# Order of one pass of a six-layer attention stage: second score piece in one, value products early

## The chip, the cores and the metric

The kernel runs on one core of one Trainium2 chip. The metric is the device time of one execution in microseconds (us). TensorE (PE), VectorE (DVE), ScalarE (ACT), GpSimd (POOL) and the queue of SyncE (SP), which only starts DMAs here, run at the same time and are held together by semaphores alone.

## The reference

The input is x, 16 sequences of 256 tokens with 128 channels. Four blocks follow one another, each with a residual and a layernorm: a state-space scan, a mixture of experts, a second scan, and six layers of windowed attention with a gated feed-forward. The change is in the last block only:

```
for i in range(6):
    x = attn_layer(shift_tokens(x), Wqkv[i], q_scale[i], k_scale[i], Wo[i]) + x
    x = ffn_layer(shift_tokens(x), ln_g[i], ln_b[i], W1[i], b1[i], W2[i], b2[i]) + x
# attn_layer: 16 heads of 64; q, k: l2norm, scale, rotary; windows of 32 queries on 64 keys
#   softmax(8 * q k^T + mask) v, then @ Wo
# ffn_layer: layernorm, @ W1, a * gelu(gate), @ W2
```

All of it is float32.

## The kernel before

`transformer_phase` holds the six layers. Its unit of work n is one sequence in one layer, so there are 96. A loop unrolled in Python, `for A, R, B, Dn, C, F in passes()`, writes 101 passes. In pass m five neighbouring units are in work at different stages: A = m is projected to q and k, R = m-1 is turned (transposed) and gets its values, B = m-2 gets its scores and its softmax, Dn = m-3 is attended and multiplied by Wo, C = m-4 goes through the feed-forward, and F, in the last 16 units only, gets the last layernorm. The order inside a pass is written out by hand, once for each engine. An engine works through its list strictly in order, and waits at a step until the semaphores of the steps that it names have been reached. Which step waits for which is written at the step's head.

The steps of TensorE in a pass before, in order: `scores(B,0,0)`, `scores(B,0,1)`, `project(A,0)`, `back(C)`, `values(R,0)` to `values(R,2)`, `scores(B,1,0)`, `project(A,1)`, `turn` 0a and 0b, `scores(B,1,1)`, `normed(C)`, `turn` 1b and 1a, `hidden(C,0)`, `values(R,3)`, `project(A,2)`, `hidden(C,1)`, `attend` parts 0 and 1, `turn` 3a, `hidden(C,2)`, `attend` parts 2 and 3, `last(F)`, `project(A,3)`, `turn` 2a and 2b, `combine(Dn)`, `turn` 3b, `contract(C)`.

A call of `scores` makes 64 small products (of half a head group, on a 64x32 piece of the array; the trace records each float32 product twice, so a whole group shows as 128 records and a half as 64) on the tile pS, into which ScalarE has copied the mask (`masked`, L1569). VectorE then takes the maximum (mx, L1409) and subtracts it (su, L1413), and pS is free for the next group. pS is half of the tile pW, in which `attend` gathers; so `attend` waits, beside four other semaphores, for su of the second group:

```
e.wait_ge(v_tt.sem, v_tt.at("tt", 2 * n + 1))
if n + 1 < NP:
    e.wait_ge(v_s.sem, v_s.at("su", 2 * n + 3))
```

`project(A,u)` (L1737) writes the one tile pQ. ScalarE squares it (`square`, L1586), VectorE multiplies it by cosines (L1441) and by sines (tile m, L1451), and only after the sines may `project(A,u+1)` start. GpSimd adds the two (`rotary_add`, L1319) and scales the sum by the norm (`unit_scale`, L1311); then `turn` (L1786) transposes it and ScalarE's `turned` (L1616) carries it to qT or kT. `turn` and `values` (L1800) share two banks of PSUM, pM0 and the last quarter of pW. The list MOVES says which uses which, in turns, and the step waits (`free`) until ScalarE has emptied the bank of the one before (`values`, L1623, or `turned`). `back(C)` (L1812) transposes what a DMA (ys<-XT) has brought after `attention_add` (L1470) of that unit; `statistics`, `root`, `normal` (L1485) and `normed` follow; `hidden` on TensorE is L1835, on VectorE L1496; `contract` is L1845, and `ffn_add` (L1504) ends the unit. In the first 15 passes `take` (L1701) transposes one more sequence behind `project(A,0)`, through a bank of pM, and ScalarE's `taken` (L1552) copies it.

Of the kernel before, what the change touches and what calls it, by code (L numbers as in the profile page):

```python
# [1133 lines left out]
def transformer_phase(nc, I, X, ident, out, layers):  # L1134
    ctx, sb, ps = tools(nc)
# [4 lines left out]
    HG = N // 2  # L1140
    LIFT = 16
    GROUPS = 2 * NW
    MOVES = "v0 v1 v2 t0a t0b t1b t1a v3 t3a t2a t2b t3b".split()
    side = {m: i % 2 for i, m in enumerate(MOVES)}
    with ctx:
        XT = sb("XT", [P, NSEQ, L])
# [29 lines left out]
        ve = sb("ve", [P, T])  # L1176
        yr = sb("yr", [P, T])
        yh = sb("yh", [P, T])
        xh = sb("xh", [P, T, D])
# [34 lines left out]
        g_h = Steps(ctx, nc, "pool_h", "h")  # L1214
        a_rt = Steps(ctx, nc, "act_rt", "ln y")
        g_nt = Steps(ctx, nc, "pool_nt", "yy hyy hyyc y")
        g_add, g_rn = Steps(ctx, nc, "pool_add", "add"), Steps(ctx, nc, "pool_rn", "0 1 3 2")
        p_tr, a_tr = Steps(ctx, nc, "pe_tr", "0a 0b 1b 1a 3a 2a 2b 3b"), Steps(ctx, nc, "act_tr", "0a 0b 1b 1a 3a 2b 2a 3b")
        p_v, a_v = Steps(ctx, nc, "pe_v", "0 1 2 3"), Steps(ctx, nc, "act_v", "0 1 2 3")
        p_s, v_s = Steps(ctx, nc, "pe_s", "s"), Steps(ctx, nc, "dve_s", "mx su")  # L1220
        a_ex, v_r = Steps(ctx, nc, "act_ex", "ex"), Steps(ctx, nc, "dve_r", "sm rc")
# [1 line left out]
        p_pv, a_ov = Steps(ctx, nc, "pe_pv", "pv"), Steps(ctx, nc, "act_ov", "1 0")  # L1223
        p_wo, v_wo = Steps(ctx, nc, "pe_wo", "wo"), Steps(ctx, nc, "dve_wo", "xa")
        p_c = Steps(ctx, nc, "pe_c", "back xn h1 h2 h3 w2")
        v_c = Steps(ctx, nc, "dve_c", "bn*2 ag*2 ve xh*2 hid0 hid1 hid2 add")
        g_c = Steps(ctx, nc, "pool_c", "rs")
        a_c = Steps(ctx, nc, "act_c", "xn ge0 ge1 ge2")
        p_f, g_f = Steps(ctx, nc, "pe_f", "tr"), Steps(ctx, nc, "pool_f", "ve rs my sh")
# [9 lines left out]
        def starts(n):  # L1239
            return n % NSEQ == 0  # L1240
# [51 lines left out]
        def _(e):  # L1292
# [9 lines left out]
            def unit_scale(n, u):  # L1302
                if n is None:
                    return
                j = 4 * n + u
                b, c = n + u // 2, (u + 2) % 4 * HEADS
                if u in (0, 3):
                    e.wait_ge(g_nt.sem, g_nt.at("y", b))
                e.wait_ge(g_add.sem, g_add.at("add", j))
                r = heads(rot[j % RING][:, :])  # L1310
                e.tensor_tensor(r, r, rn[b % 2][:, c:c + HEADS].unsqueeze(2).to_broadcast([P, HEADS, HD]), ALU.mult)\  # L1311
                    .then_inc(g_rn.sem, 1)
# [30 lines left out]
            def by_sum(n, g):  # L1343
                if n is None:
                    return
                e.wait_ge(v_r.sem, v_r.at("rc", 2 * n + g))
                ev = E[g][:, :].rearrange("p (w k) -> p w k", k=KEYS)
                e.tensor_tensor(ev, ev, rc[:, g, :].unsqueeze(2).to_broadcast([P, GROUPS, KEYS]), ALU.mult).then_inc(g_no.sem, 1)  # L1348
# [20 lines left out]
                e.tensor_scalar(fsh[:, :], fmy[:, :], -1.0, None, ALU.mult).then_inc(g_f.sem, 1)  # L1369
            for A, R, B, Dn, C, F in passes():  # L1370
                K = A if A is not None else NP if R == NP - 1 else None
                unit_scale(R, 0)
                unit_scale(R, 1)
                root(C)
                rotary_add(A, 0)
                norms_half(K)
                newton(K)
                unit_scale(R, 3)
                rotary_add(A, 1)
                unit_scale(R, 2)  # L1380
                rotary_add(A, 2)
                by_sum(B, 0)
                last_root(F)
                by_sum(B, 1)
                rotary_add(A, 3)

        @block.vector
        def _(e):
# [99 lines left out]
            def hidden(n, j):  # L1488
                if n is None:
                    return  # L1490
                if j == 0:
                    e.wait_ge(a_c.sem, a_c.at("ge2", n))
                elif j == 1:
                    e.wait_ge(p_c.sem, p_c.at("h3", n))
                a = 0 if j == 1 else L
                e.scalar_tensor_tensor(hh[:, j, :], pC[:, a:a + L], vec[:, n // NSEQ, 2 + j:3 + j], hh[:, j, :], ALU.add, ALU.mult)\  # L1496
                    .then_inc(v_c.sem, 1)
# [21 lines left out]
            for A, R, B, Dn, C, F in passes():  # L1519
                tables(A)  # L1520
                less_max(B, 0)
                cosines(A, 0)
                sines(A, 0)
                statistics(C)
                squares(A, 0)
                normal(C)
                squares(A, 1)
                cosines(A, 1)
                sines(A, 1)
                less_max(B, 1)  # L1530
                cosines(A, 2)
                hidden(C, 0)
                squares(A, 2)
                hidden(C, 1)
                sines(A, 2)
                hidden(C, 2)
                sums(B, 0)
                last_stats(F)
                sums(B, 1)
                squares(A, 3)  # L1540
                cosines(A, 3)
                probs(B, 0)
                attention_add(Dn)
                sines(A, 3)
                ffn_add(C)
                probs(B, 1)

        @block.scalar
        def _(e):
# [103 lines left out]
            for A, R, B, Dn, C, F in passes():  # L1653
                K = A if A is not None else NP if R == NP - 1 else None
                nxt = B + 1 if B is not None else 0 if A == 1 else None
                square(A, 0)
                values(R, 0)
                masked(B, 1)
                values(R, 1)
                values(R, 2)  # L1660
                square(A, 1)
                turned(R, "0a")
                turned(R, "0b")
                affine(C)
                turned(R, "1b")
                norm_log(K)
                norm_root(K)
                gelu(C, 0)
                gelu(C, 1)
                values(R, 3)  # L1670
                square(A, 2)
                gelu(C, 2)
                turned(R, "1a")
                exponents_again(C)
                exponent(B, 0)
                exponent(B, 1)
                turned(R, "3a")
                heads_out(Dn, 1)
                heads_out(Dn, 0)
                square(A, 3)  # L1680
                turned(R, "2b")
                masked(nxt, 0)
                turned(R, "2a")
                last_normal(F)
                turned(R, "3b")

        @block.tensor
        def _(e):
# [149 lines left out]
            def contract(n):  # L1838
                if n is None:
                    return  # L1840
                if starts(n):
                    e.wait_ge(w2_l, 16 * (n // NSEQ + 1))
                e.wait_ge(v_c.sem, v_c.at("hid2", n))
                for j in range(HC):
                    x = e.matmul(pC[:, 0:L], w2[:, j, :], hh[:, j, :], start=j == 0, stop=j == HC - 1)  # L1845
                x.then_inc(p_c.sem, 1)
# [11 lines left out]
            for A, R, B, Dn, C, F in passes():  # L1858
                scores(B, 0, 0)
                scores(B, 0, 1)  # L1860
                project(A, 0)
                back(C)
                values(R, 0)
                values(R, 1)
                values(R, 2)
                scores(B, 1, 0)
                project(A, 1)
                turn(R, "0a")
                turn(R, "0b")
                scores(B, 1, 1)  # L1870
                normed(C)
                turn(R, "1b")
                turn(R, "1a")
                hidden(C, 0)
                values(R, 3)
                project(A, 2)
                hidden(C, 1)
                attend(Dn, 0)
# [98 lines left out]
```

## Time and profile before

| what | value |
|---|---|
| median of 3 runs (lowest, highest) | 3939.89 us (3938.02, 3940.27) |
| the profiled execution, its span | 3942.75 us, 3940.9 us |
| PE busy | 3737.1 us, 95% |
| DVE busy | 3061.3 us, 78% |
| POOL busy | 2371.1 us, 60% |
| ACT busy | 2196.2 us, 56% |
| mean granted clock of PE | 0.981 |

Busy shares are those of the whole span; the attention stage begins near 950 us and fills the rest. In it PE is busy nearly all the time. Its products are pipelined, so a product's end overlaps the start of the next: where time is counted below, it is counted from start to start.

### The profile page before, as it was taken

What the parts mean: (1) busy time and instruction counts of PE and PEld (TensorE: products, weight loads), DVE (VectorE), ACT (ScalarE), POOL (GpSimd) and SP (SyncE); (2) the same over time, 40 slices, a digit from 0 to 9 for tenths busy, and PEclk for the clock granted to TensorE, in tenths of its full rate; (3) what the DMA queues carried; (4) which work ended last, traced back from release to release, by engine and by line L of the source; (5) the groups of instructions that cost most, each with busy time, mean ns of one, the idle gap of its engine ahead of it and who ended that gap; (6) DMA issues with size and microseconds to landing.
All of it is one profiled execution on the core that took longest, in us unless ns stands there. A gap on an engine that the chain in (4) does not pass through costs nothing.

```text
span 3940.9 us, 149191 instructions
## 1 busy us (share of the span) xinstructions
PE 3737.1 (95%) x67429; PEld 2620.1 (66%) x67429; DVE 3061.3 (78%) x5081; ACT 2196.2 (56%) x3295; POOL 2371.1 (60%) x1692
## 2 busy tenths in 40 slices
PE   5999999977899999999999999999999999999996
PEld 3777777654566666666666666676666666666664
DVE  5434443455788898899899899899998999999993
ACT  3111111143566776677667667666776676677764
POOL 2001100005677777777777777777777777778772
PEclk8999999998899999999999999999999999999997
DMA  4111111100000010000100001000000000100000
GB/s 167 44 44 63 45 44 43 44 1 5 8 12 12 11 27 25 11 11 11 29 23 11 11 14 27 22 13 12 16 22 25 11 11 16 30 19 15 15 16 13
DMA packets 50655, 98.35 MB, mean 25 GB/s; under 512 B 11611, under 2 KB 40678, under 8 KB 45542
## 3 DMA queue, kind: packets, MB, share of 16 engines
q1 hardware_dynamic: 49286, 88.42, 7.1%
q8 instruction: 532, 8.72, 0.9%
q14 instruction: 101, 0.83, 0.1%
q10 hardware_dynamic: 736, 0.40, 0.0%
HBM read 61.25 MB, written 2.36 MB: 16 GB/s over the span
## 4 chain that ended last, share of the span: by engine, by line
PE 69%; DVE 3%; issue 2%; ACT 1%; POOL 1%; DMA 0%; SPq 0%; DVEq 0%; POOLq 0%; ACTq 0%
PE pQ L1737 18%; PE pW L1775 8%; PE pW L1760 7%; PE pW L1719 7%; PE pC L1835 7%; PE pM L1786 4%; PE pM L1800 4%; PE pW L1800 4%; PE pW L1786 4%; PE pC L1845 3%; PE pC L1820 1%; DVE m L1451 1%; PE pC L1812 0%; DVE rot L1441 0%; POOL rot L1319 0%
## 5 line engine op out<-in xcount | busy, mean ns | idle before, releaser
L1319 POOL TENSOR_TENSOR rot<-rot,m 128x1024 f32<-128x1024 f32 x384 | 908.3, 2365 | 338.1 <-DVE m L1451 338.1
L1586 ACT ACTIVATE sq<-pQ 128x1024 f32<-128x1024 f32 x380 | 389.4, 1025 | 647.3 <-PE pQ L1737 631.3
L1311 POOL TENSOR_TENSOR rot<-rot,rn 128x1024 f32<-128x1024 f32 x384 | 728.7, 1909 | 7.5
L1441 DVE TENSOR_TENSOR rot<-pQ,tabl 128x1024 f32<-128x1024 f32 x380 | 463.3, 1219 | 107.9 <-ACT sq L1586 107.8
L1463 DVE TENSOR_REDUCE n<-sq 128x16 f32<-128x1024 f32 x380 | 461.1, 1213 | 103.7 <-ACT sq L1586 102.9
L1451 DVE TENSOR_TENSOR m<-pQ,tabl 128x1024 f32<-128x1024 f32 x380 | 460.9, 1213 | 3.7 <-POOL rot L1319 3.7
L597 POOL TENSOR_TENSOR b_xcT<-b_cB,b_xT 128x2048 f32<-128x2048 f32 x16 | 72.2, 4514 | 605.2 <-DMA b_cB<-b_crow 605.2
L1737 PE MATMUL pQ<-wk,xs 128*128 128x512 f32 x760 | 381.1, 624 | 10.3 <-DVE m L1451 5.6
L1737 PE MATMUL pQ<-wq,xs 128*128 128x512 f32 x760 | 380.9, 624 | 5.8 <-DMA xs<-XT 3.3
L1348 POOL TENSOR_TENSOR E<-E,rc 128x1024 f32<-128x1024 f32 x192 | 362.0, 1905 | 16.9 <-DVE rc L1423 16.9
L1760 PEld LDWEIGHTS pW<-PT,V 32*64 32x64 f32 x24576 | 293.9, 132 | 108.2 <-issue 107.6
L1760 PE MATMUL pW<-PT,V 32*64 32x64 f32 x24576 | 327.6, 232 | 32.3 <-issue 30.4
L1775 PE MATMUL pW<-oT,wo 128*128 128x256 f32 x1536 | 348.1, 380 | 3.3 <-ACT oT L1606 3.3
L1719 PEld LDWEIGHTS pW<-kT,qT 64*32 64x32 f32 x24576 | 266.8, 105 | 96.8 <-issue 47.8
L1835 PE MATMUL pC<-xnT,w 128*128 128x256 f32 x1152 | 316.8, 398 | 9.6 <-ACT hh L1638 3.8
L1719 PE MATMUL pW<-kT,qT 64*32 64x64 f32 x24576 | 316.0, 225 | 6.8 <-ACT pW L1569 4.6
L1775 PEld LDWEIGHTS pW<-oT,wo 128*128 128x128 f32 x1536 | 284.7, 190 | 38.6 <-ACT oT L1606 3.8
L1786 PEld LDWEIGHTS pW<-ident,rot 128*128 128x128 f32 x1536 | 189.6, 142 | 124.7 <-issue 110.7
L1835 PEld LDWEIGHTS pC<-xnT,w 128*128 128x128 f32 x1152 | 208.0, 194 | 79.9 <-issue 47.6
L1413 DVE TENSOR_TENSOR E<-pW,mx 128x1024 f32<-128x1024 f32 x192 | 235.2, 1225 | 20.6 <-DVE mx L1409 0.9
L1786 PE MATMUL pM<-ident,rot 128*128 128x128 f32 x1536 | 237.4, 277 | 10.6 <-issue 6.0
L1409 DVE TENSOR_REDUCE mx<-pW 128x16 f32<-128x1024 f32 x192 | 232.8, 1213 | 12.4 <-PE pW L1719 9.2
(240 smaller groups left out, 6844.8 us busy)
## 6 DMA issues: line engine op xcount, KB each, us to landing
b_cB<-b_crow SPq DMA_DIRECT2D x32, 1024.0 KB, 6.0
xs<-XT SPq DMA_DIRECT2D x192, 64.0 KB, 2.5
ys<-XT SPq DMA_DIRECT2D x192, 64.0 KB
wq<-in_wqkv SPq DMA_DIRECT2D x6, 512.0 KB, 3.6
wk<-in_wqkv SPq DMA_DIRECT2D x6, 512.0 KB, 5.2
wv<-in_wqkv SPq DMA_DIRECT2D x6, 512.0 KB, 3.6
wo<-in_wo SPq DMA_DIRECT2D x6, 512.0 KB, 4.8
w<-in_w SPq DMA_DIRECT2D x6, 384.0 KB, 4.4
```

The source lines that it names most:

```text
L1311: e.tensor_tensor(r, r, rn[b % 2][:, c:c + HEADS].unsqueeze(2).to_broadcast([P, HEADS, HD]), ALU.mult)\
L1319: e.tensor_tensor(rot[j % RING][:, :], rot[j % RING][:, :], m2[:, :, :].rearrange("p h d -> p (h d)"), ALU.add)\
L1441: e.tensor_tensor(heads(rot[j % RING][:, :]), heads(projected(j)), tabl[n // NSEQ % 2][:, t, 2 * w, :].unsqueeze(1).to_broadcast([P, HEADS ...
L1451: e.tensor_tensor(m2[:, :, :].rearrange("p h (b d) -> p h b d", b=2), projected(j).rearrange("p (h b d) -> p h b d", b=2, d=HD // 2)[:, :, ...
L1463: e.tensor_reduce(n2[:, c:c + HEADS], heads(squared(j)), AX.X, ALU.add).then_inc(v_red.sem, 1)
L1586: e.activation(squared(j), projected(j), ACT.Square).then_inc(a_sq.sem, 1)
L1719: x = e.matmul(pS[32 * j:32 * j + 32, s * 512 + w * KEYS:s * 512 + (w + 1) * KEYS], q[HD * s:HD * s + HD, 4 * g + j, WIN * w:WIN * (w + 1) ...
L1737: x = e.matmul(projected(j)[:, i * 512:(i + 1) * 512], xs[n % 3][:, t * P:(t + 1) * P], wqkv[w][:, i * 512:(i + 1) * 512], start=True, sto ...
L1760: x = e.matmul(pW[HD * s:HD * s + HD, 512 * j + L * g + WIN * v:512 * j + L * g + WIN * v + wd], V[n % NB][32 * j:32 * j + 32, v, P * g + ...
L1775: x = e.matmul(pO[:, 0:L], wo[:, c, :], oT[:, c, :], start=c == 0, stop=c == N // P - 1)
L1786: x = e.transpose(pM[b][:, c * P:(c + 1) * P], rot[j % RING][:, (4 * i + c) * P:(4 * i + c + 1) * P], ident[:, :])
L1835: x = e.matmul(pC[:, a * L:(a + 1) * L], w1[:, c, :], xnT[:, :], start=True, stop=True)
```

## The change

Only orders change; every instruction that ran before runs after. On TensorE the two halves of `scores(B,1)` stand together, later, behind `hidden(C,0)`. `values(R,3)` moves up, behind `project(A,1)`. `turn` 0a and 0b move ahead of `project(A,1)`, with `back(C)` between them. `contract` waits for hid1 in place of hid2, as VectorE's third and second hidden products change places. The banks in MOVES and the counts of the semaphores follow. ScalarE, VectorE and GpSimd get the matching orders: on VectorE the sines of the fourth projection come earlier and `attention_add` comes last.

```diff
-    MOVES = "v0 v1 v2 t0a t0b t1b t1a v3 t3a t2a t2b t3b".split()
+    MOVES = "v0 v1 v2 t0a t0b v3 t1b t1a t3a t2a t2b t3b".split()
...
-        g_add, g_rn = Steps(ctx, nc, "pool_add", "add"), Steps(ctx, nc, "pool_rn", "0 1 3 2")
+        g_add, g_rn = Steps(ctx, nc, "pool_add", "add"), Steps(ctx, nc, "pool_rn", "1 0 3 2")
...
-                if u in (0, 3):
+                if u in (1, 3):
...
+                unit_scale(R, 1)
                 unit_scale(R, 0)
-                unit_scale(R, 1)
                 root(C)
...
                 by_sum(B, 0)
+                by_sum(B, 1)
                 last_root(F)
-                by_sum(B, 1)
                 rotary_add(A, 3)
...
                 squares(A, 2)
-                hidden(C, 1)
                 sines(A, 2)
-                hidden(C, 2)
                 sums(B, 0)
                 last_stats(F)
+                hidden(C, 2)
+                hidden(C, 1)
                 sums(B, 1)
+                cosines(A, 3)
+                sines(A, 3)
+                probs(B, 0)
                 squares(A, 3)
-                cosines(A, 3)
-                probs(B, 0)
-                attention_add(Dn)
-                sines(A, 3)
                 ffn_add(C)
                 probs(B, 1)
+                attention_add(Dn)
...
                 values(R, 0)
-                masked(B, 1)
                 values(R, 1)
                 values(R, 2)
+                turned(R, "0b")
+                turned(R, "0a")
                 square(A, 1)
-                turned(R, "0a")
-                turned(R, "0b")
+                values(R, 3)
                 affine(C)
-                turned(R, "1b")
+                masked(B, 1)
                 norm_log(K)
                 norm_root(K)
                 gelu(C, 0)
                 gelu(C, 1)
-                values(R, 3)
+                turned(R, "1a")
+                turned(R, "1b")
                 square(A, 2)
                 gelu(C, 2)
-                turned(R, "1a")
...
-                e.wait_ge(v_c.sem, v_c.at("hid2", n))
+                e.wait_ge(v_c.sem, v_c.at("hid1", n))
...
                 project(A, 0)
-                back(C)
                 values(R, 0)
                 values(R, 1)
                 values(R, 2)
-                scores(B, 1, 0)
+                turn(R, "0a")
+                back(C)
+                turn(R, "0b")
                 project(A, 1)
-                turn(R, "0a")
-                turn(R, "0b")
-                scores(B, 1, 1)
+                values(R, 3)
                 normed(C)
                 turn(R, "1b")
                 turn(R, "1a")
                 hidden(C, 0)
-                values(R, 3)
+                scores(B, 1, 0)
+                scores(B, 1, 1)
                 project(A, 2)
                 hidden(C, 1)
```

## Rows read from the trace of the kernel before

**Rows 1.** Windows view, 300 us in the middle; after PEclk the DMA share, GB/s

```profile
2000.00:2300.00 300.00, 294.35 (x6600) 204.57 (x6602) 271.48 (x340) 207.71 (x300) 230.03 (x161) 1.00 0.06 15
```

**Rows 2.** Waits of PE from 1100 to 3900 us: total, times, longest

```profile
PE pW L1760 <- issue: 29.4, 59, 1.8
...
PE pQ L1737 <- DVE m L1451: 2.8, 11, 0.3
```

**Rows 3.** Timeline of PE in one pass: start, duration, engine, line, operation

```profile
2419.77 1.98 PE L1737 MATMUL pQ<-wq,xs 128*128 128x512 f32 x4
2421.59 0.38 PE L1812 MATMUL pC<-ident,ys 128*128 128x128 f32 x2
2421.91 1.07 PE L1800 MATMUL pM<-wv,xs 128*32 128x256 f32 x16
...
2423.70 1.07 PE L1800 MATMUL pM<-wv,xs 128*32 128x256 f32 x16
2424.70 0.86 PE L1719 MATMUL pW<-kT,qT 64*32 64x64 f32 x64
2425.49 1.98 PE L1737 MATMUL pQ<-wq,xs 128*128 128x512 f32 x4
2427.31 0.60 PE L1786 MATMUL pW<-ident,rot 128*128 128x128 f32 x4
2427.74 0.60 PE L1786 MATMUL pM<-ident,rot 128*128 128x128 f32 x4
2428.27 0.86 PE L1719 MATMUL pW<-kT,qT 64*32 64x64 f32 x64
...
2432.22 1.98 PE L1737 MATMUL pQ<-wk,xs 128*128 128x512 f32 x4
...
2435.00 1.60 PE L1760 MATMUL pW<-PT,V 32*64 32x64 f32 x128
2436.52 0.65 PE L1786 MATMUL pM<-ident,rot 128*128 128x128 f32 x4
...
2438.03 1.84 PE L1760 MATMUL pW<-PT,V 32*64 32x64 f32 x128
2439.81 1.98 PE L1737 MATMUL pQ<-wk,xs 128*128 128x512 f32 x4
```

**Rows 4.** Timeline of ACT in the same pass

```profile
2423.04 0.60 ACT L1623 ACTIVATE V<-pM 128x512 f32<-128x512 f32 x1 [0.23 <-PE pM L1800]
2423.54 1.02 ACT L1569 ACTIVATE pW<-mask 128x1024 f32<-128x1024 f32 x1
...
2427.51 1.03 ACT L1586 ACTIVATE sq<-pQ 128x1024 f32<-128x1024 f32 x1 [1.95 <-PE pQ L1737]
2428.43 0.59 ACT L1616 ACTIVATE qT<-pW 128x512 f32<-128x512 f32 x1
```

**Rows 5.** Timeline of DVE in the same pass

```profile
2428.56 1.22 DVE L1463 TENSOR_REDUCE n<-sq 128x16 f32<-128x1024 f32 x1 [0.64 <-ACT sq L1586]
...
2431.96 1.22 DVE L1409 TENSOR_REDUCE mx<-pW 128x16 f32<-128x1024 f32 x1
2433.28 1.23 DVE L1413 TENSOR_TENSOR E<-pW,mx 128x1024 f32<-128x1024 f32 x1
```

**Rows 6.** Timeline of PE, a pass with two stalls by issue

```profile
2197.19 0.81 PE L1835 MATMUL pC<-xnT,w 128*128 128x256 f32 x3 [0.79 <-issue]
...
2200.94 0.30 PE L1760 MATMUL pW<-PT,V 32*64 32x32 f32 x3 [1.47 <-issue]
```

**Rows 7.** DMA view, 1100 to 3900 us: queue, packets, MB, share of 16 engines

```profile
q8 instruction: 483, 7.91, 1.2%
```

**Rows 8.** Timeline of PE, values behind a take in an early pass

```profile
1087.98 1.07 PE L1800 MATMUL pM<-wv,xs 128*32 128x256 f32 x16 [0.95 <-ACT XT L1552]
```

**Rows 9.** Timeline of DVE near the end: the attention add, then the feed-forward add

```profile
3914.20 0.42 DVE L1470 TENSOR_TENSOR XT<-pW,XT 128x256 f32<-128x256 f32 x1 [4.09 <-PE pW L1775]
...
3915.49 0.48 DVE L1504 SCALAR_TENSOR_TENSOR XT<-pC,b,XT 128x256 f32<-128x256 f32 x1 [0.87 <-PE pC L1845]
```

More of the change, by code:

```diff
@@ L1216, in transformer_phase @@
         g_nt = Steps(ctx, nc, "pool_nt", "yy hyy hyyc y")
-        g_add, g_rn = Steps(ctx, nc, "pool_add", "add"), Steps(ctx, nc, "pool_rn", "0 1 3 2")
-        p_tr, a_tr = Steps(ctx, nc, "pe_tr", "0a 0b 1b 1a 3a 2a 2b 3b"), Steps(ctx, nc, "act_tr", "0a 0b 1b 1a 3a 2b 2a 3b")
+        g_add, g_rn = Steps(ctx, nc, "pool_add", "add"), Steps(ctx, nc, "pool_rn", "1 0 3 2")
+        p_tr, a_tr = Steps(ctx, nc, "pe_tr", "0a 0b 1b 1a 3a 2a 2b 3b"), Steps(ctx, nc, "act_tr", "0b 0a 1a 1b 3a 2b 2a 3b")
         p_v, a_v = Steps(ctx, nc, "pe_v", "0 1 2 3"), Steps(ctx, nc, "act_v", "0 1 2 3")
@@ L1225, in transformer_phase @@
         p_c = Steps(ctx, nc, "pe_c", "back xn h1 h2 h3 w2")
-        v_c = Steps(ctx, nc, "dve_c", "bn*2 ag*2 ve xh*2 hid0 hid1 hid2 add")
+        v_c = Steps(ctx, nc, "dve_c", "bn*2 ag*2 ve xh*2 hid0 hid2 hid1 add")
         g_c = Steps(ctx, nc, "pool_c", "rs")
@@ L1492, in hidden @@
                     e.wait_ge(a_c.sem, a_c.at("ge2", n))
-                elif j == 1:
+                elif j == 2:
                     e.wait_ge(p_c.sem, p_c.at("h3", n))
@@ L1680, in _ @@
                 square(A, 3)
+                masked(nxt, 0)
                 turned(R, "2b")
-                masked(nxt, 0)
                 turned(R, "2a")
+                turned(R, "3b")
                 last_normal(F)
-                turned(R, "3b")
         @block.tensor
```

## The prediction, made before the changed kernel was run

> **What bounds the kernel now.** I read the windows view first, for the load of each engine in the middle of the attention stage; then the waits of PE; then the timeline of one pass on three engines; last the places where PE stalls for no semaphore. The window shows PE busy for 294.35 of 300 us at full granted clock, with DVE next at 271.48 [rows 1]. A pass takes 29.5 us when nothing disturbs it, so only what shortens PE's own sequence can gain, and any wait that an order adds on PE is paid in full.
>
> In the waits of PE the reader is to see that semaphores cost little: 2.8 us for the sines (tile m) [rows 2]. The largest wait is "issue", 29.4 us in 59 places, all in `attend`: PE waits there for nothing on another engine.
>
> The timeline of PE gives the pass by sections between the four projections, p0 to p3. The first is 2419.77 to 2425.49, 5.72 us; the second goes to 2432.22, 6.73 us; the third to 2439.81, 7.59 us [rows 3]. The fourth, back to the next p0, is untouched on PE. In the first two products follow each other closely. In the third `attend` takes 1.52 us the first time (2435.00 to 2436.52) and 1.78 us the second (2438.03 to 2439.81) [rows 3]: 0.26 us more for the same records, a wait for sines or for issue.
>
> **First section.** It loses `back` ahead of the values (it stays, later), and half a score group: 2424.70 to 2425.49, 0.79 us. It gains two turns, which take p1 to 2427.74 less one projection: 2.25 - 1.82 = 0.43 us each; the projection's 1.82 is 2419.77 to 2421.59 [rows 3]. By content: 5.72 - 0.79 + 0.86 = 5.79 us. But the values now begin at once, at p0 + 1.82, and each bank must be emptied by ACT. The third values start at 1.82 + 1.79 = 3.61 (first to third: 2421.91 to 2423.70) [rows 3]. ACT takes a bank 1.13 us after the product began (2421.91 to 2423.04), for 0.60 us, and PE goes on 0.06 us after that [rows 3, 4]: 3.61 + 1.13 + 0.60 + 0.06 = 5.40. Turn 0b uses that bank, so it starts no sooner, and p1 comes at 5.40 + 0.43, about 5.84. The cost is 0.12 us, and if the bank is free in time, 0.07 us.
>
> **Second section.** It loses both turns, with the dearer second one (2427.74 to 2428.27, 0.53 us), and the other half group; it gains a whole group. A whole dense group of 128 records takes 1.52 us where two halves take 1.58 [rows 3]. Content: 6.73 - 0.43 - 0.53 - 0.79 + 1.52 = 6.50 us. ACT sets a bound too: its square begins 2.02 us after p1 and leaves ACT free 0.92 us later (2427.51 to 2428.43) [rows 4]; the values (0.60) then free the bank of turn 1a at 2.02 + 0.92 + 0.60 + 0.06 = 3.60, where PE would want it at 1.82 + 1.00 + 0.27 + 0.43 = 3.52 (values as 2423.70 to 2424.70; the two transposes of `normed` at about the 0.32 of `back`, less the 0.05 that a change of tile costs). That makes 6.58. The mask copy (1.02 us [rows 4]) now stands behind `affine`, just ahead of the scores that need it, and ends as `hidden(C,0)` ends: no time to spare, none lost by the sum. On DVE the chain to the sines is as before: from p1 to the end of the sines is 3.07 us to the reduction of the squares (2425.49 to 2428.56) and 3.49 us for three operations (2428.56 to 2431.96, plus an overlap of 0.09) [rows 3, 5]. So p2 can't start before p1 + 6.61. I take 6.61: 0.12 us gained. The first two sections together cost nothing.
>
> **Third section.** With hid1 behind the sines, DVE has them about 0.4 us sooner, and PE's content is 7.33 us (7.59 - 0.26). This gains up to 0.26 us, but only in passes without an issue stall, since a stall of 0.26 us or more covers it. PE stalled in 59 `attend` groups [rows 2] of about 91 full passes; I take 0.03 us a pass, and 0.26 as the other bound.
>
> **The stall by issue.** When PE has resumed after a stall at 2197.19, it stalls again 128 records later, with three records of the group left, and resumes at 2200.94, 3.75 us on [rows 6]. With its weight load a record is two instructions, so this is a stretch of 256; PE's code arrives by a DMA queue in packets of 7.91 MB / 483 = 16.4 KB [rows 7]. A stretch that PE runs in less than about 3.75 us makes it wait for the next. Across the two parts of `attend` 128 records take about 2.9 us, so the full stall would be 0.8 us; most are shorter. I read the difference thus: `attend` stands behind five semaphores and the last is su of the second group. Before, su ends at 2433.28 + 1.23 = 2434.51 and `attend` starts at 2435.00 [rows 3, 5], so PE's sequencer may run 0.49 us ahead and call for code sooner. After, the scores end 1.60 us after their start, at p2 + 0.08; mx and su take 2.55 us (2431.96 to 2434.51), so su ends at p2 + 2.68, and `attend` would start at p2 + 2.78 as before (2432.22 to 2435.00). The lead shrinks to 0.10 us. The price lies between 0 and 0.39 us a pass. I take 0.05, near the low end, because PE can build a lead again while it works through the group. Trainium skill, "Runtime: NRT & Kernel Launch", section "Instruction fetch mechanics": the instruction memory is refilled in blocks of 16 KiB, 256 instructions, while the current block runs, and the cost of a boundary is mostly hidden. The trace agrees with the block and not with "hidden" in `attend`; by the page's rule this term would be 0, by my reading of the rows up to 0.39.
>
> **Edges.** Of the 15 passes with a take the first three fill the pipeline and are long for other reasons. In the other 12 `values` wait for ACT behind it (0.95 us in every second one [rows 8]); before, `back`'s 0.32 us lay inside that wait or beside it, now it comes after: 0.32 a pass, 4 us. At the end there is no projection to hide the path attention add, DMA, `back`. The add now stands behind `ffn_add`: it would start at 3915.49 + 0.48 instead of 3914.20, 1.8 us later [rows 9], and in the pass before it also behind a transpose of the kind that takes DVE 1.2 us (as the wide operations of [rows 5]), 2.9 us. Together 5 us. In the middle of the stage the later add costs nothing: by the order it ends near the start of the next p0, and `back` has moved later by 3.3 us, with the values and turn 0a as its cover. If the DMA were late there, each us would fall on p1. GpSimd's swapped scales end sooner than before, because the sines of the fourth projection, for which its last addition waits, now stand ahead of a transpose; so turn 0a finds its half done. If they ended later, each us past p0 + 4.6, where turn 0a starts, would fall on PE.
>
> **Sum.** 91 passes at (+0.12 - 0.12 - 0.03 + 0.05) = +0.02: +2 us; takes +4; the end +5: +11 us on the profiled execution's 3942.75, 3954. The profile lies 3 us above the median of 3939.89, so against the runs the forecast is 3951.
>
> **Rivals.** (1) The lead is lost for good: if PE issues a dense group no faster than it executes it, 0.39 us less lead costs 0.3 to 0.39 in each pass: 91 x 0.35 = 32 in place of 5, so 3978; half of that, 3965. For it speaks that a block's 3.75 us less the 2.9 us of the group leaves 0.8 us of stall and most are near half of that, which is what a lead of 0.4 to 0.5 us would hide; against it, that the same lead can come from a queue that PE's sequencer refills while a group runs. It decides from su ending less than about 0.3 us before `attend`. (2) Faster: the waits on banks don't arise (0.07 in place of 0.12), p2 follows content (6.50 to 6.58, -0.18), because the sines' wake-up is quicker than I allow, and the third section keeps a third of its 0.26 us: so 0.07 - 0.19 - 0.09 = -0.21 a pass, -19 us, and with 6 us of edges: 3927. For it speaks that the sections' contents sum to less than before and that the 0.26 us at p3 is a wait and no work; against it, that the DVE chain between p1 and p2 is as long as before. (3) No change: sections cancel, the edges hide (the end's chain may lie on attention instead): 3941.
>
> **How the numbers follow.** 0.2%, 8 us, is about what a measurement of this kernel tells from no change. The forecast gets 0.40, of it 0.27 above 3948 and 0.13 below; rival 1 0.23, rival 2 0.25, rival 3 0.12. Slower 0.50, same 0.25, faster 0.25. The range goes from rival 2's 3927 to 3972, between the two prices of rival 1; the forecast's own range is 3942 to 3960.
>
> **What would show it.** In the profile after: p0 to p1 near 5.84, p1 to p2 near 6.6, one group of 128 records of scores ahead of p2; su ending within 0.2 us before `attend`; the issue wait of L1760 at 29 us or, for rival 1, near 50. Section three shorter than 7.5 us in passes without a stall. At the end `back` waits longer for its DMA. The prediction is wrong if `back` waits for the DMA in the middle, or if the issue stalls fall: then my reading of the lead is wrong.

## The result, and the profile after

The changed kernel takes 4055.03 us (median of 4 runs, 4044.82 to 4062.52) where the kernel before takes 3940.08 beside it (3938.02 to 3940.70): a ratio of 1.0288, 95% interval 1.0275 to 1.0301. It is slower, as forecast, but by 115 us in place of 11, and far outside the range of 3927 to 3972. The profiled execution took 4055.46 us, its span is 4053.7 us: 112.8 more than the span before.

First the windows view over the same 300 us as [rows 1]:

```profile
2000.00:2300.00 300.00, 292.20 (x6412) 198.98 (x6412) 265.35 (x335) 203.67 (x291) 223.30 (x153) 0.99 0.06 15
```

PE is still busy for 292.20 of 300 us, yet got through 6412 records in place of 6600, 2.8% fewer. No other engine took over: DVE, ACT and POOL all fell with it. Next the waits of PE from 1100 to 3900 us, beside [rows 2]:

```profile
PE pW L1760 <- issue: 70.1, 85, 2.5
PE pW L1719 <- issue: 7.2, 9, 1.8
PE pQ L1737 <- DVE m L1451: 7.2, 5, 1.5
```

Waiting by issue (PE waits for nothing on another engine) in `attend` went from 29.4 to 70.1 us, and a place is new: the second score group itself, 7.2 us. With the small rows, stalls by issue sum to 88.1 us where they were 42.7. The timeline of PE shows a pass without a large stall, beside [rows 3]:

```profile
2876.96 1.98 PE L1737 MATMUL pQ<-wq,xs 128*128 128x512 f32 x4
2878.88 1.07 PE L1800 MATMUL pM<-wv,xs 128*32 128x256 f32 x16
...
2880.66 1.07 PE L1800 MATMUL pM<-wv,xs 128*32 128x256 f32 x16
2881.67 0.66 PE L1786 MATMUL pW<-ident,rot 128*128 128x128 f32 x4
2882.16 0.38 PE L1812 MATMUL pC<-ident,ys 128*128 128x128 f32 x2
2882.55 0.63 PE L1786 MATMUL pM<-ident,rot 128*128 128x128 f32 x4
2883.01 1.88 PE L1737 MATMUL pQ<-wq,xs 128*128 128x512 f32 x4
...
2888.12 1.48 PE L1719 MATMUL pW<-kT,qT 64*32 64x64 f32 x128
2889.54 1.98 PE L1737 MATMUL pQ<-wk,xs 128*128 128x512 f32 x4
2891.36 1.03 PE L1835 MATMUL pC<-xnT,w 128*128 128x256 f32 x4
2892.46 0.76 PE L1760 MATMUL pW<-PT,V 32*64 32x64 f32 x50
...
2896.47 1.18 PE L1760 MATMUL pW<-PT,V 32*64 32x64 f32 x92 [0.36 <-issue]
2897.59 1.98 PE L1737 MATMUL pQ<-wk,xs 128*128 128x512 f32 x4
```

The sections are 6.05 (2876.96 to 2883.01), 6.53 and 8.05 us; the forecast was 5.84, 6.61 and a third section under its old 7.59. Two lines of DVE and one of ACT in this pass stand beside [rows 4, 5]:

```profile
2889.65 1.22 DVE L1409 TENSOR_REDUCE mx<-pW 128x16 f32<-128x1024 f32 x1 [0.18 <-PE pW L1719]
2890.98 1.23 DVE L1413 TENSOR_TENSOR E<-pW,mx 128x1024 f32<-128x1024 f32 x1
```

```profile
2881.80 0.60 ACT L1623 ACTIVATE V<-pM 128x512 f32<-128x512 f32 x1 [0.33 <-PE pM L1800]
```

su ends at 2892.21 and `attend` starts 0.25 us later, 2.92 us after p2 where it was 2.78. In 83 of 92 passes this distance is 0.26 us, the time that a wait for su took to let PE go in the kernels with su late below: in the changed kernel su releases `attend` in nearly every pass, where before it had ended 0.49 us ahead.

**Where the 112.8 us are.** I cut the spans at each p0, p1, p2 and p3. The first full pass begins 5.5 us later (1060.32 in place of 1054.81), the time behind the last p0 is 11.4 us longer (144.6 in place of 133.2), and the 91 passes between are 96 us longer. By the means over the passes the first section is 6.25 in place of 5.85 us (91 x 0.40 = +36.5), the second 6.66 in place of 6.74 (-7), the third 8.88 in place of 8.11 (+70.5), the fourth 9.51 in place of 9.56 (-4).

The third section's share is not spread evenly. The timeline of PE in a pass of the kind that costs most:

```profile
3516.21 1.03 PE L1835 MATMUL pC<-xnT,w 128*128 128x256 f32 x4
3517.17 1.42 PE L1719 MATMUL pW<-kT,qT 64*32 64x64 f32 x120
3519.04 0.32 PE L1719 MATMUL pW<-kT,qT 64*32 64x64 f32 x8 [0.46 <-issue]
3519.29 1.98 PE L1737 MATMUL pQ<-wk,xs 128*128 128x512 f32 x4
3521.11 1.03 PE L1835 MATMUL pC<-xnT,w 128*128 128x256 f32 x4
3522.23 1.43 PE L1760 MATMUL pW<-PT,V 32*64 32x64 f32 x111
3526.16 0.52 PE L1760 MATMUL pW<-PT,V 32*64 32x64 f32 x17 [2.50 <-issue]
```

A block of code ends in the last products of the score group (a stall of 0.46 us); 8 + 4 + 4 + 111 = 127 records later the next block ends, in the first part of `attend`, and PE stands for 2.50 us. From resume to resume it is 7.12 us, where [rows 6] had 3.75. Stalls in `attend`'s first part, with PE standing still more than a microsecond after it began, occur in 18 passes and sum to 37.8 us; before there were 3, 4.7 us in all. The third section lasts 11.18 us on average in those 18 passes and 8.04 in the passes before that have none, so each costs 3.1 us, of which 2.1 are the stall. Part of the rest is the clock, as the windows view shows around the stall of the pass at 3112.65:

```profile
3115.60:3119.36 3.76, 1.67 (x129) 1.47 (x129) 3.64 (x4) 3.73 (x5) 3.74 (x2) 1.00 0.02 4
3119.36:3123.70 4.34, 4.34 (x145) 3.47 (x137) 3.53 (x6) 0.61 (x2) 4.02 (x2) 0.61 0.01 4
3123.70:3128.00 4.30, 4.30 (x25) 3.11 (x21) 1.56 (x4) 4.20 (x5) 2.09 (x2) 1.00 0.01 4
```

PE was busy for 1.67 of 3.76 us, and in the next 4.34 us its granted clock is 0.61, a mixture of the levels 2.4 and 1.2 GHz; then it is 1.00 again. In 13 of the 18 places the clock of the 4 us that begin 0.5 us behind the resume is 0.50 to 0.67, in the other 5 it is 1.00. Beyond their stalls the 13 sections are 1.2 us longer than 8.04, the 5 are 0.6 us longer: by this comparison the clock accounts for some 0.6 us in each of the 13, 8 us in all. By the clock's records PE was at the lower level for 75 us of the 91 passes, before for 20. So 18 x 3.1 = 56 us after, 3 x 2.0 = 6 before: 50 us of the 112.8 are these passes. The third section of the other 73 lasts 8.31 us, 0.27 more each (20 us), of which 0.14 is `attend`'s later start.

### The profile page after: what moved, and what is told of

The parts are those of the page before. It is cut to its first block, busy times and chain, and to the rows that moved or that the text cites. A ratio compares the mean times of both kernels' runs of the same rounds, so it can differ in the third digit from the quotient of the medians.

```text
span 4053.7 us, 149191 instructions
## 1 busy us (share of the span) xinstructions
PE 3775.9 (93%) x67429; PEld 2609.1 (64%) x67429; DVE 3090.5 (76%) x5081; ACT 2226.8 (55%) x3295; POOL 2368.7 (58%) x1692
## 4 chain that ended last, share of the span: by engine, by line
PE 68%; issue 4%; DVE 2%; POOL 1%; ACT 1%; DMA 0%; SPq 0%; POOLq 0%; DVEq 0%; ACTq 0%
PE pQ L1737 17%; PE pW L1775 8%; PE pW L1760 8%; PE pC L1835 6%; PE pW L1719 6%; PE pM L1786 5%; PE pW L1786 5%; PE pW L1800 4%; PE pM L1800 4%; PE pC L1845 3%; PE pC L1820 1%; ACT sq L1586 1%; POOL rot L1319 1%; PE pC L1812 0%; POOL rot L1311 0%
## 5 line engine op out<-in xcount | busy, mean ns | idle before, releaser
L1760 PE MATMUL pW<-PT,V 32*64 32x64 f32 x24576 | 337.8, 236 | 82.3 <-issue 71.3
L1760 PEld LDWEIGHTS pW<-PT,V 32*64 32x64 f32 x24576 | 303.6, 135 | 167.5 <-issue 166.9
L1737 PE MATMUL pQ<-wq,xs 128*128 128x512 f32 x760 | 370.3, 610 | 11.4 <-DVE m L1451 8.2
L85 POOL TENSOR_TENSOR yr<-ve,yh 128x2 f32<-128x2 f32 x96 | 69.5, 724 | 444.1 <-DVE ve L1478 444.1
L1719 PEld LDWEIGHTS pW<-kT,qT 64*32 64x32 f32 x24576 | 256.1, 105 | 74.9 <-issue 40.5
L1719 PE MATMUL pW<-kT,qT 64*32 64x64 f32 x24576 | 288.8, 227 | 9.7 <-issue 7.2
L1786 PEld LDWEIGHTS pW<-ident,rot 128*128 128x128 f32 x1536 | 178.3, 142 | 138.6 <-issue 121.1
L1606 ACT ACTIVATE oT<-pW 128x1024 f32<-128x1024 f32 x192 | 186.3, 1022 | 144.8 <-PE pW L1760 144.8
```

The costliest lines, as they stand in the source:

```text
L1719: x = e.matmul(pS[32 * j:32 * j + 32, s * 512 + w * KEYS:s * 512 + (w + 1) * KEYS], q[HD * s:HD * s + HD, 4 * g + j, WIN * w:WIN * (w + 1) ...
L1737: x = e.matmul(projected(j)[:, i * 512:(i + 1) * 512], xs[n % 3][:, t * P:(t + 1) * P], wqkv[w][:, i * 512:(i + 1) * 512], start=True, sto ...
L1760: x = e.matmul(pW[HD * s:HD * s + HD, 512 * j + L * g + WIN * v:512 * j + L * g + WIN * v + wd], V[n % NB][32 * j:32 * j + 32, v, P * g + ...
L1786: x = e.transpose(pM[b][:, c * P:(c + 1) * P], rot[j % RING][:, (4 * i + c) * P:(4 * i + c + 1) * P], ident[:, :])
```

## The experiments

Ten kernels were run. From here on "B" alone stands for the kernel before and "A" for the changed one; inside a call, as in `scores(B,1)`, the letters are the units. A "large" stall is one of over a microsecond in the first part of `attend`, more than a microsecond after it began.

**su late in the kernel before.** My forecast priced the shrunken lead of su before `attend`. Here su of the second group is made late by one more product on DVE:

```diff
+                if g == 1:
+                    e.tensor_tensor(pad[:, :], tab[:, 0, :], tab[:, 0, :], ALU.mult)
                 e.wait_ge(v_s.sem, v_s.at("mx", i))
```

> The kernel before with one more VectorE product of 128x256 (about 0.4 us) between the maximum and the subtraction of the second score group, so that su ends later and attend is released at the last moment, as in the changed kernel (there attend starts 2.92 us after p2, before 2.78). Nothing is made denser. Theory A (the late release of attend is what makes the code stalls grow): the issue wait of L1760 between 1100 and 3900 us goes from 29 towards 70 us, with waits of over 2 us in attend's first part, and the time rises by 40 us or more. Theory B (the dense score group shortly before attend makes them grow): L1760's issue wait stays at 25 to 35 us, attend starts 0.1 to 0.2 us later, and the time rises by 9 to 18 us.

4077.16 us, ratio 1.0363 (1.0344 to 1.0382). The added product took 1.92 us (median; 0.415 at best), so this became a larger delay than planned. Waits of PE (three lines were added to the code, so L1760 is L1763):

```profile
PE pW L1763 <- DVE E L1416: 119.3, 89, 1.4
PE pW L1763 <- issue: 34.1, 63, 2.0
```

`attend` stands 1.34 us for su in 89 passes and starts 0.26 us after it, as in A, so no lead is left at all; yet its stalls by issue are 34.1 us in 63 places, hardly more than in B, as theory B had it. The delay was paid as a semaphore's wait. The stalls don't come from the lead.

**su slightly late.** The same, with a copy from PSUM that took 0.41 us.

```diff
+                if g == 1:
+                    e.tensor_copy(pad[:, :], pS[:, 0:L])
                 e.wait_ge(v_s.sem, v_s.at("mx", i))
```

> The kernel before with a small VectorE copy (128x256 from PSUM, about 0.35 us) ahead of su of the second group, in place of the product of the first try, which took 1.9 us. attend then starts about 0.1 to 0.2 us later than p2 + 2.78. Theory A: all issue waits rise from 43 us by 15 or more, with waits over 1.2 us twice as many as the 11 of before. Theory B: they stay at 40 to 48 us, and the time rises by 9 to 18 us by the later start alone.

3939.96 us, ratio 1.0010 (1.0000 to 1.0019).

```profile
PE pW L1763 <- issue: 27.1, 49, 2.1
```

```profile
2517.69 1.98 PE L1740 MATMUL pQ<-wk,xs 128*128 128x512 f32 x4
2520.46 1.60 PE L1763 MATMUL pW<-PT,V 32*64 32x64 f32 x128
```

```profile
2518.83 1.21 DVE L1416 TENSOR_TENSOR E<-pW,mx 128x1024 f32<-128x1024 f32 x1
```

`attend` starts 2.77 us after p2 as before and stalls no more: 39.3 us by issue in all. The copy fell mostly into the gap that DVE leaves between mx and su, so the lead shrank only from 0.49 to 0.36 us, and the time rose by 4 us, not by 9 to 18. This kernel alone proves little. The first experiment, with no lead at all, refutes the step of my forecast that priced the lead, and the third, with more lead than B, bears that out.

**Scores ahead of the hidden product (A).**

```diff
-                affine(C)
                 masked(B, 1)
+                affine(C)
...
-                hidden(C, 0)
                 scores(B, 1, 0)
                 scores(B, 1, 1)
+                hidden(C, 0)
```

> The changed kernel with the whole second score group ahead of hidden(C,0) in place of behind it (and ScalarE's mask copy ahead of affine), so su ends about 1 us sooner against attend; the group stays whole, and one slow step more stands between it and attend. Theory A: attend starts 2.78 us after p2 again, the issue wait of L1760 falls from 70 to 25 to 40 us, and the time falls by 30 to 60 us against the changed kernel. Theory B: the issue wait stays above 55 us, since the group is as dense and nearly as near, and the time falls by less than 20 us.

4034.44 us, ratio 1.0253 (1.0236 to 1.0270). Stalls by issue are 77.6 us (88.1 in A), with 14 large ones in place of 18; the group now waits for its mask, 18.1 us in 90 places. su now ends 0.66 us ahead of `attend`, more than in B, and four records more stand between the group and `attend`: both change little.

**`back` first again (A).**

```diff
+                attention_add(Dn)
                 squares(A, 3)
                 probs(B, 1)
-                attention_add(Dn)
...
                 project(A, 0)
+                back(C)
                 values(R, 0)
...
                 turn(R, "0a")
-                back(C)
                 turn(R, "0b")
```

> The changed kernel with back(C) behind project(A,0) and attention_add behind the first transpose of probabilities, as before. It tests the first section alone. If the 0.34 us that p0 to p1 grew by come from back's place between the turns, the section falls from 6.05 to about 5.85 us and the time by 15 to 20 us; the run's end is 5 to 10 us shorter too. If they come from the values' banks and the turns, the section stays above 6.0 and only the end gains. The issue wait of L1760 stays near 70 us by both theories.

4062.76 us, ratio 1.0343 (1.0313 to 1.0374). PE waits 71.0 us by issue in `attend`, as in A, and:

```profile
PE pM L1786 <- ACT V L1623: 19.7, 89, 0.2
```

The first section is 6.26 us: turn 0b now waits 0.22 us for its bank. `back` between the turns was the better place, and isn't what made the section long. The time behind the last p0 is 8 us shorter than in A, but the kernel as a whole is slower, by 8 us by the times and by 22 by the ratios.

**The whole group in B, at the place of A.** Only the scores move; the values stay where they are in B.

```diff
-                scores(B, 1, 0)
                 project(A, 1)
...
-                scores(B, 1, 1)
                 normed(C)
...
                 hidden(C, 0)
+                scores(B, 1, 0)
+                scores(B, 1, 1)
                 values(R, 3)
```

> The kernel before with one thing moved: both halves of the second score group stand behind hidden(C,0), ahead of values(R,3); nothing else moves. Values (16 records of 1.0 us) and p2 and hidden(C,1) lie between the group and attend. Theory A: su ends about 1 us later than before but p2 is later as well, so attend is not released late, and the issue wait of L1760 stays near 30 us. Theory B: it rises to 45 us or more, with waits of over 2 us in attend's first part. The time rises by 20 us or more by both, since p1 can't come sooner than the sines allow and the second section grows by 0.7 us.

4089.72 us (one run).

```profile
PE pW L1786 <- ACT qT L1616: 54.4, 88, 0.6
PE pQ L1737 <- DVE m L1451: 46.6, 94, 1.5
PE pW L1760 <- issue: 43.2, 77, 1.8
PE pW L1719 <- issue: 12.5, 19, 1.2
```

Two waits on banks and sines come in (101 us), so its time isn't comparable. Its stalls by issue are: 65.0 us in all, halfway between B and A, with a values product of 1 us standing between the group and p2. By the place that was named beforehand neither theory is met: L1760 has 43.2 us, and its longest stall is 1.8 us, not over 2; 10 are large.

**The whole group in B, early.** Ahead of `project(A, 1)`, far from `attend`.

```diff
                 scores(B, 1, 0)
+                scores(B, 1, 1)
                 project(A, 1)
...
-                scores(B, 1, 1)
                 normed(C)
```

> The kernel before with the second score group whole, but where its first half stood, ahead of project(A,1), more than 7 us ahead of attend. Theory B with nearness: all issue waits stay at 43 to 52 us (before: 43). Theory B without nearness (any whole group costs it): 60 us or more, as with the whole group behind hidden(C,0), 64. The time rises by some 50 us by the sections alone: p0 to p1 near 6.45 us, p1 to p2 at the DVE bound of 6.6.

3995.6 us (one run); 54.3 us of that is a wait of the turns for ACT.

```profile
PE pW L1786 <- ACT qT L1616: 54.3, 91, 0.9
PE pW L1760 <- issue: 24.4, 49, 2.1
```

A whole group brings no more stalls by itself, where it stands far from `attend`: by issue they are 44.6 us, as in B.

**Halves apart in A.** All else is the changed kernel.

```diff
                 values(R, 3)
+                scores(B, 1, 0)
                 normed(C)
...
                 hidden(C, 0)
-                scores(B, 1, 0)
                 scores(B, 1, 1)
```

with `masked(B, 1)` ahead of `turned(R, "0b")` on ACT, which the earlier half needs.

> The changed kernel with the second score group in two halves again: one behind values(R,3), the other behind hidden(C,0); ScalarE copies the mask ahead of turned 0b. The values stay early, so the first section keeps its new order. Theory B (a whole group near attend makes code stalls grow): all issue waits of PE from 1100 to 3900 us fall from 88 us to 45 to 60, and the time falls by 30 to 50 us against the changed kernel; p0 to p1 stays at 6.05 us. Theory C (the stalls belong to the new order of the first two sections, whatever the group's shape): they stay above 80 us and the time doesn't fall by more than 10 us.

3986.76 us, ratio 1.0126 (1.0111 to 1.0140).

```profile
PE pW L1760 <- issue: 39.6, 70, 1.9
```

The largest single effect of the study: 64 to 68 us of the 115 (by the ratios to the kernel before, and by the times) go with one half, and its mask, moved by four steps. Stalls by issue fall to 53.5 us, large ones in `attend`'s first part from 18 (37.8 us) to 6 (10.9 us). The sections stay 6.05 and 6.53 us.

**Halves apart, `back` first.** The edit of "`back` first again", on top.

> The halves-apart kernel (changed kernel, the second group in two halves of 64 products, one behind the values product and one behind the hidden product; 3986.76 us) with back(C) again ahead of the turned copy of the second group, right behind project(A, 0), and attention_add as before. If the 0.34 us of section 1 (p0 to p1) hangs on the order of back and the turned copies, section 1 falls from 6.05 to about 5.7 us and the time by 91 x 0.3 = 27 us to 3960 us; if it hangs on the values products that stand ahead of both (as the changed kernel with back first said, 6.26), it rises to about 6.25 us and the time by 91 x 0.1 to 0.2, about 10 to 15 us, to 4000 us.

4013.76 us, ratio 1.0189 (1.0172 to 1.0206). The first section is 6.26 us with the wait for ACT (20.0 us in 90 places). It falls on the side of the second reading, but costs 27 us where 10 to 15 were expected: the large stalls rise to 11 (21.3 us) and stalls by issue to 65.3 us, though the halves stand apart. What stands further ahead of `attend` counts as well, and the runs don't show how.

**hid1 behind the sines in B.** The one part of the change from which the forecast had expected a gain:

```diff
                 squares(A, 2)
-                hidden(C, 1)
                 sines(A, 2)
+                hidden(C, 1)
                 hidden(C, 2)
```

> The kernel before with one thing moved: VectorE's hidden(C,1) behind the sines of the third projection. The changed kernel has this too. By my sum the wait of 0.26 us at p3 goes, but only in passes without a code stall: 0.03 us a pass, 3 us in all, 3932. If the stalls don't cover it, up to 0.26 in each pass, 20 us. If it costs (hid2 and the softmax sums come later), 0 to 5 us more.

3931.17 us (12 runs), ratio 0.9984 (0.9976 to 0.9993). A gain of 0.16%, between 3 and 9 us: small and resolved, and the only kernel here that beats both.

**su late in the changed kernel.** With the group there, why does PE get its next block only some 7 us after the last resume? The product of the first experiment, in A:

> The changed kernel with one more VectorE product of 128x256 (into a tile of its own that nobody reads) ahead of su of the second head group; in the kernel before this product took 1.92 us and put attend 1.4 us later. It asks what sets the 6.6 to 7.1 us between two stalls by issue one block apart, the first of them in the last products of the second head group, the second in the first part of attend. Theory H (the call for the next code goes out only when TensorE's sequence is past attend's wait for su): the interval grows with the wait to about 8.0 to 8.4 us, the stall in attend's first part stays at about 2.2 us, and the time rises by the full delay, 91 x about 1.3 us = 118 us, to about 4170 us. Theory F (a fetch that runs by itself, slowed by something that the second group's density brings): the interval stays at 6.6 to 7.1 us, the stall shrinks from 2.2 to about 0.9 us, stall by issue in all falls from 88 to about 50 us, and the time is about 4135 us.

4186.61 us (one run). Waits of PE, and the timeline of a pass in which the group stalls:

```profile
PE pW L1763 <- DVE E L1416: 114.5, 86, 2.3
PE pW L1763 <- issue: 65.5, 65, 2.6
```

```profile
1440.26 1.41 PE L1722 MATMUL pW<-kT,qT 64*32 64x64 f32 x121
1442.86 0.31 PE L1722 MATMUL pW<-kT,qT 64*32 64x64 f32 x7 [1.19 <-issue]
...
1448.22 1.49 PE L1763 MATMUL pW<-PT,V 32*64 32x64 f32 x112 [2.26 <-DVE E L1416]
1451.62 0.52 PE L1763 MATMUL pW<-PT,V 32*64 32x64 f32 x16 [1.91 <-issue]
```

PE had 2.26 us more, standing for su, and the block was still not there: 8.76 us after the resume in the group, and 3.40 us after `attend` began. Over all such places PE resumes 3.08 to 3.99 us after `attend` began in A (18 places, mean 3.55) and 2.82 to 3.98 us after it here (21 places, mean 3.59), while the resumes in the group, where there is one, lie 6.6 to 7.1 us back in A and 6.7 to 8.8 here. The stall's median is 2.1 us in A and 2.2 here. The time rose by 131 us in place of 118, and stalls by issue stay at 88.9 us in all. Theory F, by which the stall should have shrunk to 0.9 us, is refuted. Theory H fits this pair: the resume moves with `attend`'s start, though the interval between the two resumes, 7.6 us on average where A had 6.8, is under the 8.0 to 8.4 that H had named in seven of nine places, where PE stood only 0.25 to 0.72 us for su because the group had stalled already.

H isn't enough, however. "su late in the kernel before" has the same wait, and its code is cut into blocks at the same records: wherever two kernels stall in the first part of `attend` in the same pass, they stall at the same record. These stalls place the end of a block between records 95 and 127 of that part in 22 passes. Large stalls stand at 21 of these places here, and at 4 with su late in B. The same pass, first there, then here:

```profile
3668.49 1.58 PE L1763 MATMUL pW<-PT,V 32*64 32x64 f32 x128 [1.34 <-DVE E L1416]
3670.01 0.66 PE L1789 MATMUL pM<-ident,rot 128*128 128x128 f32 x4
```

```profile
3764.01 1.52 PE L1763 MATMUL pW<-PT,V 32*64 32x64 f32 x121 [1.40 <-DVE E L1416]
3767.45 0.48 PE L1763 MATMUL pW<-PT,V 32*64 32x64 f32 x7 [1.92 <-issue]
```

In the first PE waited 1.34 us for su as well, and the next block was there when PE came to its end, 1.3 us after `attend`'s start. So the wait alone doesn't hold the code up; with the dense group right ahead of it, it seems to, and why is open.

## Why the prediction was wrong, point by point

**The term "stall by issue" failed.** It was +0.05 us a pass, with 0.39 as its upper bound, on the reading that PE's sequencer calls for code sooner when su ends well before `attend`. With su late in B that lead is gone entirely and the stalls don't move (44.9 us by issue in all, 42.7 in B); with the scores ahead of `hidden` the lead is longer than in B, and they stay at 77.6. What the runs show instead: the place of the dense group decides most of it. Stalls by issue are 43 us with the halves apart in the old order and 45 with the group whole but early; 53.5 with the halves apart in the new order (65 with `back` first as well), 65 with a values product behind the whole group, 78 with `hidden` behind it, 88 to 91 with the group right ahead of p2, `hidden` and `attend`. Between the group and `attend` lie 8 records, so 128 + 8 + 128 records come within some 6 us, with the wait for su in their midst.

The prediction's own rule, a stall where 128 records take less than about 3.75 us, would not have given this either. It does give stalls inside the group: PE runs the 127 records ahead of them in 2.0 to 3.9 us, and A has 9 such stalls of 0.4 to 1.8 us, 7.2 in all. In `attend` it gives none: from the resume at 3519.04 PE reached the block's end at 3522.23 + 1.43 = 3523.66, after 4.6 us, and stood for 2.50 all the same. Nor does a shorter stretch always stall: in the pass of B with p2 at 1798.69 a block's 128 records went by in 2.3 us, and `attend` ran through without a stall, where A in that pass stalled for 2.45 us behind record 123. So a fixed time from block to block was the wrong model: where both ends show, 6.6 to 7.1 us passed in place of 3.75.

Rival 1 had the sign and the kind of the wait, but as a loss of up to 0.39 us in every pass (3978), by the same lead, not of 3.1 us in one of five. The clock was left out altogether; by the comparison above it is some 8 us of the 115. The same paragraph of the prediction also set `attend` 0.10 us after su's end. Released by su it starts 0.26 after, so 2.92 in place of 2.78 us after p2: 0.14 us a pass, 13 us that the forecast had at nothing. Of the Trainium skill's rule ("Runtime: NRT & Kernel Launch", "Instruction fetch mechanics") the trace bears out the block of 256 instructions. That a boundary is mostly hidden holds by number, not by cost: A fetched 468 packets of code between 1100 and 3900 us and waited by issue 104 times, but these waits are 88.1 us.

That the kernel came out slower, as forecast, is in the main luck: 9 of the forecast's 11 us were edges and 2 us were the 91 passes, which lost 96.

What stays open: in B blocks end at the same 22 places in `attend`, and only the 3 that begin in the last three records before it bring a large stall; the other 19 bring none. 9 of A's 18 follow a stall within the group itself, of which B has none. Whether a block that came late is what puts its successor's call behind the wait was not tried. Nor is it shown why PE resumes a little sooner with the scores ahead of `hidden` (2.06 to 3.59 us after `attend` began).

**First section: mechanism right, size off.** 5.84 was forecast, 6.05 measured: +0.34 us a pass in place of +0.12, 31 us over 91 passes. The bank of turn 0b is the bound, as the sum had it. But p0 to the values is 1.92 us where `back` had come after 1.82, and the turn starts 0.15 us after ACT is through (2881.80 + 0.60 = 2882.40, to 2882.55), not 0.06; the projection comes 0.46 after it, not 0.43: 0.10 + 0.09 + 0.03 = 0.22 of 0.21 missing. The durations came from rows in which another kind of product followed. The kernel with `back` first confirms the bound, since there turn 0b's wait for ACT shows by itself. The remaining 5.5 of the section's 36.5 us lie in few passes: in the 11 of these passes with a take the section grew by 0.55 us, not by 0.12 + 0.32 = 0.44, and in the 5 at a new layer it is 7.55 to 7.67 us where it was 6.42 to 6.53, with p1 waiting for the sines (1.46 us in the pass at 2442.16). That wait was not foreseen.

**Second section: right within 0.08 us.** 6.61 was forecast, 6.53 measured: the sines, which were to be the bound, end 6.46 us after p1 (2888.25 + 1.22, less 2883.01), not 6.56. Of the 0.20 us that this gains in an ordinary pass, 18 us in all, stalls inside the group give back 7.2, and the means differ by only 0.08 (7 us).

**Third section: the gain exists.** -0.03 us a pass was forecast, 3 us; alone in B it gave 6.3 us (0.16% of 3940), nearer to that than to the bound of 0.26 us a pass. In A nothing of it is to be seen; the stalls and `attend`'s start, 0.14 us later, would cover it, which is argued and not shown.

**Edges.** +9 us was forecast, 5 of them at the end. The waits of the last two `back` were forecast well: 2.9 and 1.8 us more, and they grew by 2.8 and 1.7.

```profile
4000.39 0.62 PE L1812 MATMUL pC<-ident,ys 128*128 128x128 f32 x2 [4.58 <-DMA ys<-XT]
...
4027.84 0.69 PE L1812 MATMUL pC<-ident,ys 128*128 128x128 f32 x2 [3.45 <-DMA ys<-XT]
```

Before, these waits were 1.76 and 1.77 us. But the time behind the last p0 grew by 11.4 us. Among what the forecast hadn't looked at there: PE waits 8.1 us for DVE's normalized rows in place of 5.4, and 2.9 us for su at `attend`, where it had not waited. The takes came to 11 x 0.21 = 2.3 us beyond the ordinary growth, where 4 were forecast. Another 5.5 us are lost while the pipeline fills, which the forecast hadn't looked at either. That `back` does not wait for its DMA in the middle was right.

## What to carry to other kernels

Where an engine stalls by issue, look for the densest run of 256 instructions after the change and for what stands behind it: here a whole group right ahead of a wait and of another dense group cost most, and the same group put early cost nothing in stalls. To join two half groups can cost more in code than it saves in changes of tile. The resume-to-resume time of the trace before doesn't price such a place: it was 3.75 us and became 6.6 to 7.1. Where an engine is released at once by the semaphore that it waits for, count the release too (0.26 us here). Look at the clock behind every stall of some 2 us. A duration from start to start holds only for the same pair of neighbours: take it from a row where the same operation follows.

## What was not expected of the hardware

- Behind a dense group and a wait for a semaphore, PE resumed 2.8 to 4.0 us after it had passed the wait, whether 3.1 or 5.4 us had gone by since the resume before. With the same wait and the halves of the group apart and earlier, 18 of 22 blocks were there in time.
- The granted clock was 0.50 to 0.67 over the 4 us behind 13 of 18 stalls of 1.5 to 2.5 us, in stretches where PE was otherwise busy. In B the stalls of 0.79 and 1.47 us of [rows 6] left it at 1.00.
- A DVE product of 128x256 with both operands in SBUF took 1.92 us at the median and 0.415 at best (su late in B). In 94 of 96 places it began under a running GpSimd product, and it ended 0.28 us after that product's end in every one of them; in the 2 where GpSimd stood idle it took 0.415. A copy of the same size from PSUM took 0.411 to 0.416 us in all 96 places.
